# A GNN layer followed by a mixture of 64 experts: LayerNorm steps reordered, routing ranks by a scan and bf16 products, the table of slots built in bf16 ahead of the shared expert's outputs

### What is the reference?

```python
x = x + _L0_gnn_ref(_layernorm(x), edge_index, ...)
xt = _layernorm(x)
scores = sigmoid(xt @ Wg.T + bg)
w, idx = top_k(scores, 2);  w = w / w.sum(-1)
nx = layernorm without scale of xt
h  = silu(nx @ (gamma_e*W1_e) + b1p_e) * (nx @ (gamma_e*W3_e) + b3p_e)   # for each chosen expert e
y  = sum over the two experts of w * (h @ W2_e + b2_e)
nxs = nx * gs + bs
hs = silu(nxs @ Ws1 + bs1) * (nxs @ Ws3 + bs3)                           # the shared expert
z  = hs @ Ws2 + bs2
x  = x + y + z
```

### What was edited?

On VectorE, `gnn_sum` of a step now stands ahead of `x1_scale` of the group two steps back. The ten additions become one `tensor_tensor_scan` over hits that lie expert by expert; hits, running sums, triangle and ones are bf16 (four small operations, `rank_masks`, prepare the bf16 constants), and the triangle has 1 subtracted. The ranks are cut by experts (48 and 16) where they were cut by tiles.

The one-hots are bf16. The payload of a slot no longer contains the tile's number; ScalarE adds it by a second set of one-hots, `tile_hi`, scaled by 2 x 128 x t (nine operations), so the table is a sum of 20 + 18 bf16 products where it was 20 float32 products.

On TensorE, the ranks stand behind the first half of `shared_up(0)` and ahead of its second half; the table of slots stands ahead of `shared_down(0)` and `shared_down(1)`; `shared_up(2)` waits for less; and the second half of `shared_up(3)` leaves the place ahead of the loop for `aside` of step 0. The products go to other banks of PSUM (`UP_BANKS`) and wait for other readers (`UP_FREE`). On VectorE, `shared_hidden(0)` and the pieces behind it move back by one place each.

```diff
+    BESIDE = {0: (("half", 3),), 2: (("up", 4),), 3: (("cw", 0), ("cw", 1)), 4: (("up", 5),), 5: (("cw", 2),), 6: (("down", 3),),
...
+    UP_BANKS = ((4, 5), (1, 2), (4, 5), (3, 5), (1, 7), (1, 7))
+    UP_FREE = ((0, 0), (0, 0), (1, 1), (0, 3), (4, 4), (5, 5))
...
                 else:
+                    if n == 1:
+                        act.wait_ge(s("route_step"), 2)
+                        for t in range(1, NT):
+                            o = act.activation(tile_hi[:, 2 * t:2 * t + 2, :], tile1h[:, 2 * t:2 * t + 2, :], ACT.Identity,
+                                               scale=2.0 * P * t)
+                        o.then_inc(s("tile_hi"), 1)
                     for m in range(M):
                         shared_gate(M * n + m)
...
-            shared_up(0)
-
-            pe.wait_ge(s("before_done"), 1)
-            for t0, t1 in ((0, 8), (8, NT)):
-                o = ps[:, 6 + t0 // 8, 0:(t1 - t0) * NEX]
-                pe.matmul(o, tri[:, :], hits[:, t0:t1, :].rearrange("p t e -> p (t e)"), start=True, stop=False)
-                pe.matmul(o, ones[:, :], before[:, t0:t1, :].rearrange("p t e -> p (t e)"), start=False, stop=True)
-            pe.matmul(ps[:, 7, 2 * NEX:3 * NEX], ones[:, :], before[:, NT, :], start=True, stop=True).then_inc(s("pe_rank"), 1)
+            shared_half(0, 0)
+
+            pe.wait_ge(s("lg_read"), NT)
+            pe.wait_ge(s("route_step"), 1)
+            for n, (e0, e1) in enumerate(RANKS):
+                o = ps[:, 6 + n, 0:(e1 - e0) * NT]
+                pe.matmul(o, tri_b[:, :], hits[:, e0:e1, :].rearrange("p e t -> p (e t)"), start=True, stop=False)
+                pe.matmul(o, ones_b[:, :], upto[:, e0:e1, :].rearrange("p e t -> p (e t)"), start=False, stop=True)
+            pe.matmul(ps[:, 7, 3 * NEX:4 * NEX], ones_b[:, :], upto[:, :, NT - 1], start=True, stop=True).then_inc(s("pe_rank"), 1)
+            shared_half(0, 1)
             shared_up(1)
             shared_up(2)
-            pe.wait_ge(s("lg_read"), NT)
+
+            pe.wait_ge(s("route_step"), 3)
+            for k in range(2 * NT):
+                pe.matmul(ps[:, 0, 0:NCOL], rank1h[:, k, :], tile_lo[:, k, :], start=(k == 0), stop=False)
+            pe.wait_ge(s("tile_hi"), 1)
+            for k in range(2, 2 * NT):
+                o = pe.matmul(ps[:, 0, 0:NCOL], rank1h[:, k, :], tile_hi[:, k, :], start=False, stop=(k == 2 * NT - 1))
+            o.then_inc(s("pe_slots"), 1)
             pe.wait_ge(s("hs_done"), M)
             shared_down(0, SPARE[1])
             shared_down(1, SPARE[0])
...
-            shared_up(3)
+            shared_half(3, 0)
...
             for step in range(G + 4):
+                if step < G:
+                    gnn_sum(step)
                 if 0 <= step - 2 < G:
                     x1_scale(step - 2)
-                if step < G:
-                    gnn_sum(step)
...
-            v.memset(before[:, 0, :], 0.0)
-            link(v.tensor_tensor(hits[:, :, :], oh[:, :, 0, :], oh[:, :, 1, :], ALU.add))
-            for t in range(NT):
-                link(v.tensor_tensor(before[:, t + 1, :], before[:, t, :], hits[:, t, :], ALU.add))
-            v.nop().then_inc(s("before_done"), 1)
-            shared_hidden(0)
+            link(v.tensor_tensor(hits[:, :, :], oh[:, :, 0, :].rearrange("p t e -> p e t"), oh[:, :, 1, :].rearrange("p t e -> p e t"), ALU.add))
+            link(v.tensor_tensor_scan(upto.rearrange("p e t -> p (e t)"), within.rearrange("p e t -> p (e t)"),
+                                      hits.rearrange("p e t -> p (e t)"), 0.0, ALU.mult, ALU.add))
+            v.nop().then_inc(s("route_step"), 1)
             v.wait_ge(s("pe_rank"), 1)
...
-            shared_hidden(1)
+            shared_hidden(0)
             v.wait_ge(s("nx_out"), 16 * NT)
             v.wait_ge(s("pe_nxT"), NT)
...
+            link(v.tensor_tensor(tile1h[:, :, :], iota_b[:, 0:NCOL].unsqueeze(1).to_broadcast([P, 2 * NT, NCOL]),
+                                 tile_b[:, :].unsqueeze(2).to_broadcast([P, 2 * NT, NCOL]), ALU.is_equal))
+            v.nop().then_inc(s("route_step"), 1)
+            v.tensor_tensor(rank1h[:, :, :], iota_b[:, :].unsqueeze(1).to_broadcast([P, 2 * NT, P]),
+                            rank_b[:, :].unsqueeze(2).to_broadcast([P, 2 * NT, P]), ALU.is_equal)
+            v.tensor_tensor(tile_lo[:, :, :], tile1h[:, :, :], pay_b[:, :].unsqueeze(2).to_broadcast([P, 2 * NT, NCOL]),
+                            ALU.mult).then_inc(s("route_step"), 1)
+            shared_hidden(1)
```

More of the change, by code:

```diff
@@ L326, in gnn_moe_kernel @@
         onehots = Carver(nxb[:, :, :].rearrange("p t d -> p (t d)"), NT * D)
-        rank1h = onehots([P, 2 * NT, P])
-        tile1h = onehots([P, 2 * NT, NCOL])
+        rank1h = onehots([P, 2 * NT, P], BF16)
+        tile1h = onehots([P, 2 * NT, NCOL], BF16)
+        tile_lo = onehots([P, 2 * NT, NCOL], BF16)
+        tile_hi = onehots([P, 2 * NT, NCOL], BF16)
+        iota_b = onehots([P, P], BF16)
+        rank_b = onehots([P, 2 * NT], BF16)
+        tile_b = onehots([P, 2 * NT], BF16)
+        pay_b = onehots([P, 2 * NT], BF16)
         lg = router([P, NT, NEX])
@@ L332, in gnn_moe_kernel @@
         tmp = router([P, NT, 2, NEX])
-        hits = router([P, NT, NEX])
-        before = router([P, NT + 1, NEX])
+        hits = router([P, NEX, NT], BF16)
+        upto = router([P, NEX, NT], BF16)
+        within = router([P, NEX, NT], BF16)
+        tri_b = router([P, P], BF16)
+        ones_b = router([P, P], BF16)
         eidx = sb("eidx", [P, NT, 2])
@@ L996, in logits, with shared_half @@
                 o.then_inc(s("pe_lg"), 1)
-            def shared_up(k):
+            def shared_half(k, w):
                 n, m = k // M, k % M
@@ L1038, in _ @@
             shared_down(1, SPARE[0])
-            pe.wait_ge(s("onehots"), 1)
-            for k in range(2 * NT):
-                o = pe.matmul(ps[:, 0, 0:NCOL], rank1h[:, k, :], tile1h[:, k, :], start=(k == 0), stop=(k == 2 * NT - 1))
-            o.then_inc(s("pe_slots"), 1)
-            shared_up(3)
+            shared_half(3, 0)
             def aside(j):
-                for name, count in (("zh_added", DOWN0 + beside(j, "down")), ("hs_done", 4 + beside(j, "up")),
+                for name, count in (("zh_added", DOWN0 + beside(j, "down")), ("hs_done", 3 + beside(j, "half") + beside(j, "up")),
                                     ("cwT_done", beside(j, "cw"))):
@@ L1054, in aside @@
                         shared_up(k)
+                    elif kind == "half":
+                        shared_half(k, 1)
                     elif kind == "down":
@@ L1566, in bias_low, with rank_masks @@
                 link(v.tensor_copy(bt[low_rows, :, :], bst[low_rows, :, :]))
+            def rank_masks():
+                v.wait_ge(s("tri_done"), 5)
+                v.tensor_scalar(tri_b[:, :], tri[:, :], -1.0, None, ALU.add)
+                v.tensor_copy(ones_b[:, :], ones[:, :])
+                link(v.memset(within[:, :, :], 1.0))
+                v.memset(within[:, :, 0:1], 0.0)
             G = len(LNG)
             for step in range(G + 4):
+                if step < G:
+                    gnn_sum(step)
                 if 0 <= step - 2 < G:
                     x1_scale(step - 2)
-                if step < G:
-                    gnn_sum(step)
                 if 0 <= step - 1 < G:
```

62 lines of the change are left out of this document (32 added, 30 removed).

### What did one profiled run look like?

How to read it: one execution, slowest core, us unless ns; L and a number is a source line. 1 busy time by engine, 2 the same in 40 slices (tenths; PEclk the granted TensorE clock), 3 DMA queues, 4 the chain that set the end, 5 groups by cost and what they waited for, 6 DMA issues and landing times. The chain is left out here.

```text
span 748.0 us, 9448 instructions
## 1 busy us (share of the span) xinstructions
PE 612.7 (82%) x3091; PEld 297.1 (40%) x3091; DVE 486.6 (65%) x950; ACT 234.5 (31%) x575; POOL 263.0 (35%) x281
## 2 busy tenths in 40 slices
PE   2979996534999999999089999999999999998940
PEld 2645665522333333333077453443333333332310
DVE  5886778897999999998777745533233333332307
ACT  1563554514755443435276210111111111111110
POOL 3000005775777777778400011222222222222210
PEclk9898998655999999999655999999999999998985
DMA  8433667866779977795721007999999999999929
GB/s 258 122 82 100 158 157 240 252 182 174 209 211 336 361 227 211 212 371 177 273 85 56 1 19 276 397 379 409 414 414 412 409 414 411 380 379 414 364 79 364
DMA packets 68135, 194.30 MB, mean 260 GB/s; under 512 B 14539, under 2 KB 15621, under 8 KB 68086
## 3 DMA queue, kind: packets, MB, share of 16 engines
q1 hardware_dynamic: 37270, 100.70, 37.2%
q0 software_dynamic: 19600, 56.41, 23.9%
q10 hardware_dynamic: 11216, 36.58, 12.6%
HBM read 184.31 MB, written 16.58 MB: 269 GB/s over the span
## 5 line engine op out<-in xcount | busy, mean ns | idle before, releaser
L599 POOL DMA_INDIRECT y_rows<-nxb,slot_tab x33 | 34.3, 1040 | 193.1 <-ACT nxb L784 191.2
L1711 DVE TENSOR_TENSOR nxb<-ps,nxb 128x256 f32<-128x256 f32 (+1 forms) x33 | 14.0, 424 | 134.3 <-PE ps L1075 73.1
L569 POOL DMA_INDIRECT nxb<-h_rows,srcx x50 | 47.5, 951 | 128.8 <-DMA h_rows<-ring 108.9
L1075 PE MATMUL ps<-arena,nxb 128*64 128x512 f32 x352 | 82.1, 609 | 0.0
L569 POOL DMA_INDIRECT ring<-h_rows,srcx x74 | 71.0, 960 | 23.5 <-issue 20.7
L969 PE MATMUL ps<-ring,edge 128*128 128x512 f32 x148 | 67.3, 603 | 7.4 <-issue 6.8
L825 PE MATMUL ps<-ident,nxb 128*128 128x128 f32 (+1 forms) x248 | 49.5, 321 | 20.3 <-ACT nxb L731 19.7
L825 PEld LDWEIGHTS ps<-ident,nxb 128*128 128x128 f32 (+1 forms) x248 | 39.2, 207 | 65.2 <-issue 57.7
L1088 PE MATMUL ps<-arena,nxb 128*64 128x512 f32 x260 | 63.9, 604 | 0.9 <-DVE nxb L1714 0.9
L1445 DVE TENSOR_TENSOR xn<-ps,xn 128x512 f32 x88 | 60.9, 692 | 2.4 <-PE ps L969 1.5
L781 ACT ACTIVATE nxb<-ps 128x256 f32<-128x256 f32 (+1 forms) x33 | 12.7, 384 | 155.5 <-PE ps L1075 155.5
(11 more groups left out here) (300 smaller groups left out, 1047.0 us busy)
## 6 DMA issues: line engine op xcount, KB each, us to landing
arena<-in_L_ffn_W_dram SPq DMA_DIRECT2D x47, 1024.0 KB, 12.4
arena<-in_L_ffn_W_dram ACTq DMA_DIRECT2D x29, 1024.0 KB, 10.4
edge<-in_L_ffn_W_dram SPq DMA_DIRECT2D x20, 1024.0 KB, 12.6
arena<-edge_keys SPq DMA_DIRECT2D x22, 320.0 KB
ring<-y_rows SPq DMA_DIRECT2D x9, 512.0 KB, 6.9
ring<-edge_keys SPq DMA_DIRECT2D x10, 320.0 KB
h_rows<-ring SPq DMA_DIRECT2D x10, 256.0 KB, 2.0
nx_rows<-nxb SPq DMA_DIRECT2D x10, 256.0 KB, 2.0
```

Of the source, the lines that this page charges most:

```text
L569: pool.indirect_dma_start(out=slot(k), out_offset=None, in_=h_d[:, :], in_offset=bass.IndirectOffsetOnAxis(ap=srcx[:, k:k + 1], axis=0)).t ...
L599: pool.indirect_dma_start(out=y_d[:, :], out_offset=bass.IndirectOffsetOnAxis(ap=at, axis=0), in_=yo[:, u, :], in_offset=None, bounds_chec ...
L1075: o = pe.matmul(ps[c, 2 + k, :], xgT[:, k, a, c], w13[b][:, x, :, a, :], start=False, stop=(a == A - 1), skip_group_check=True)
```

### What were the times without the change?

| | |
|---|---|
| median of 3 runs | 751.66 us (750.05 to 753.65) |
| profiled execution, its own time | 749.77 us |
| its span | 748.0 us |
| TensorE matmuls busy | 612.7 us, 82% of the span |
| VectorE busy | 486.6 us, 65% |
| ScalarE, GpSimd busy | 234.5 us, 263.0 us |
| moved by DMA | 194.30 MB, mean 260 GB/s |

### Did it help?

New time over old: 0.9885, so faster.

The changed kernel takes 741.77 us (median of 6 runs, 740.28 to 744.42) where the kernel before takes 750.41 us beside it (6 runs, 748.88 to 753.65): a ratio of 0.9885, interval 0.9857 to 0.9912, that is 8.6 us less, with 6.6 to 10.7 as bounds. The profiled execution took 740.28 us, its span is 738.5 us.

What follows compares the result with a forecast made beforehand. TensorE's path to the first `up`, which releases the experts' weight stream, was taken as the bound; -3.85 - 8.2 + 2.1 = -9.95 us gave 739.8 profiled, 741.7 us as median, range 738 to 745.5.

Steps and rivals of the forecast that it cites:

- Normalisation reordered: Normalisation: statistics fit into VectorE's wait for ScalarE's roots, -3.85 us; bounds -4.0 and -2.5.
- rival that normalisation gains little: Normalisation: ScalarE becomes the limit, four groups lose 3 us of the gain, 744.7 us; chance 0.07.
- (1): Ahead of the first `up`: the second half of `shared_up(3)` leaves this place, -3.46 us.
- (2): Routing on TensorE: the ranks become bf16 products, -1.65 us, or -0.95 if still at half clock.
- no wait: Ranks behind the first half of `shared_up(0)`: TensorE needn't wait for VectorE; at most 0.4 us if the clock rises sooner.
- rival of the clock's earlier rise: Shared expert's first products: TensorE's clock rising earlier made the gain; named with the experiments, without a chance.
- (3): Table of slots on TensorE: 38 bf16 products replace 20 float32 ones, -2.8 us; at worst -0.2.
- (4): Waits up to the first `up`: VectorE level with TensorE's 40 instructions, two waits go, -0.3 us in all.
- rival that VectorE takes the chain: Routing: strided rank reads out of PSUM and the table's ScalarE operations add time, 743 to 744.5 us; chance 0.13.
- Step 0: Loop's first step: gets the moved half, 3.46 us, of which idle time hides 1.39, so +2.1 us.
- The stream follows: Expert loop: weight stream from step 1 on lies 10 us sooner; the rival that it doesn't, 748 to 752, chance 0.05.
- The clock stays down: Behind the first half of `shared_up(0)`: rival that 40 instructions run at half clock, +17.3 us, 759; chance 0.03.

Runs made afterwards that it cites:

- second trace of before: The kernel before, unchanged, profiled a second time: 751.98 us in its one run.
- second trace of the changed kernel: The changed kernel run again, unchanged: 743.31 us (741.46 to 745.91), 0.9888 of the kernel before.
- late ranks: Changed kernel with the ranks' products behind both halves of shared_up(0) instead of between them: 747.56 us, 0.9921 of the kernel before.

### Why was the prediction right, and where it was not?

The forecast time, direction and mechanism held: 741.7 against 741.77. That the two times meet within 0.1 us is luck: the difference was forecast as 9.95 us and is 8.6 (6.6 to 10.7), and the median of before was 751.66 when the forecast was made and 750.41 beside the changed kernel. One step failed, that the ranks would not wait, and its cost was cancelled by the clock. By its steps:

**Normalisation reordered**, -3.85: F to L fell by 2.90 (2.8 forecast). The piece ahead of F fell by 1.25 (1.2 forecast): F comes 12.94 to 12.95 us behind the end of GpSimd's additions in the three traces with the old order, and 11.67 to 11.69 in the ten with the new one. That makes -4.15; the slip of 0.15 us in ScalarE's order did not come, and the bound of -4.0 was passed by as much. The rival that normalisation gains little has fallen.

**(1)** The half, -3.46: 3.41 us by eight more instructions, 3.44 by the half put back without the wait that came with it.

**(2)** The ranks, -1.65: from L to the point where ranks and 16 instructions are done it was 12.09 us and is 408.41 - 401.24 + 3.43 = 10.60, so -1.49. Two errors cancel here. The step "no wait" failed: the sum of the hits took 1.56 us, where the forecast had kept the 0.76 us of the same sum before (its row is in the last section), and the clock rose 3.3 us behind the first product and not 5.3, so TensorE was ready 0.8 us sooner and VectorE 0.7 us later than forecast, and the wait is 1.04 us. What was mis-sized is the wait (0 to 0.4 forecast); the sum survived because the early clock paid for it, which is luck. In the second trace of before, where the clock rose early too, the 12.09 us are 10.97, and the ranks' part is only -0.4. So the rival of the clock's earlier rise is worth up to 1.1 us of this term, and nothing of the others. The five products took 0.81 us (0.7 forecast).

**(3)** The table, -2.8: 1.41 us against 4.42, so -3.0.

**(4)** The waits. VectorE 425.56 - 408.41 = 17.15 us behind the ranks, TensorE's 40 instructions 17.17: level, as forecast, and the doubled one-hot shows that there is no slack. The three one-hots cost 1.66 + 2.83 + 1.65 = 6.14 us, 1.1 ns an element, where 5.9 were forecast; bf16 brought them nothing. By the Trainium skill (Vector Engine (DVE) Microarchitecture Reference, section 5.1, Performance modes) an operand that repeats one element keeps a two-source operation at one element a cycle; these rows agree with it. `tile_hi` on ScalarE took 2.0 us and was done ahead of `tile_lo`. The rest of L to W is -8.74 + 3.46 + 1.49 + 3.01 = -0.8, where -0.3 was forecast; 0.35 of it lies ahead of `up`, where the forecast had the 0.22 of the idle column. The rival that VectorE takes the chain came true ahead of the ranks (hits and scan) and was close behind them, but its price did not come: ranks out of PSUM with a stride cost 1.16 + 0.48 = 1.64 us, against 1.22 and 0.41 before.

**Step 0**, +2.1: W to T grew by 1.61. Of the half's 3.44 us 1.83 were hidden, where the forecast had 0.33 + 1.06 = 1.39 from the earlier trace rows. Those are idle times as recorded, and a product's record runs on while the next one may start: the first two of the ranks are recorded with 0.36 us each and start 0.20 apart. By the starts, four transposes hold up the next instruction by 0.59 us and two by 0.23 in the changed kernel; before, by 1.08 (453.49 - 452.41) and 1.57 (455.06 - 453.49). That is 0.49 + 1.34 = 1.83 us of idle time. So the mis-sized term is the idle time that the half could fill.

**Sum.** From the end of GpSimd's additions to T: -1.25 - 2.90 - 8.74 + 1.61 = -11.3 us in the first pair of traces, and -10.4 in the second, where the clock of before rose early too. Forecast -9.95. **The stream follows.** Up to the first read of the experts' results, counted in the same way, the gain is -10.6 and -11.0 us in the two pairs: T to that read takes 259.7 and 261.3 us before, 260.4 and 260.7 in the changed kernel. The summing behind it took 22.5 and 22.4 us before and 23.2 and 23.6 in the changed kernel, and 22.8 to 24.0 in the other kernels, so that at the end of the span -9.9 and -9.8 us are left. The runs' 8.6 and 8.4 also hold the graph part, which ends anywhere between 356 and 361 us. For a single edit of 3.4 us the end is less certain: the loads moved by all of it, the end of the span by 1.4 to 2.0. Over the thirteen rows of the table F to E grows by 0.9 us for each us of F to T (a straight line, standard error 0.12), with 1.3 us of scatter.

**The clock stays down** did not come: 0.50 ends inside the first half of `shared_up(0)`. It is a real price all the same, 1.4 and 1.65 us in the two kernels with a wait of 2.8 us.

### What carries over to other kernels?

When two engines work towards one point, write down both arrival times to a tenth before counting a gain: here they met at 425.56 and 425.58 us, and the two edits that delayed VectorE's side cost the whole delay, and a slow clock on top. Read an idle piece that other work is to fill from the starts of the instructions around it, and not from the idle column: here 1.83 us against 1.39. Move a wait-free piece of work (the statistics, eight products) into the idle time that the trace shows, and then look at what it used to cover: the table had to go ahead of `shared_down` because the gather lost eight instructions of cover. Compare traces from an event inside the stage, and first find an event that repeats.

### What was not expected of the hardware?

**Strides on VectorE.** Timeline of VectorE, kernel before, the sum of the hits:

```profile
408.12 0.76 DVE L1595 TENSOR_TENSOR xn<-xn 128x640 f32<-128x640 f32 x1
```

The same sum of 640 elements took 0.76 us there, in float32, read in rows of 64 and written in a row, 1.56 with both sources read with a stride of 128 float32 elements into bf16, and 3.00 read as before and written as bf16 with a stride of ten elements. How much of the 0.80 us between the first two is the stride and how much the bf16 output, no run separates.

**The clock falls in a wait or behind it.** In the kernel with the doubled one-hot TensorE waited 2.76 us, and the clock fell to 1.2 GHz before the wait was over (0.89 in 428 to 429) and rose past 432. With the late ranks it waited 2.86 us, the products up to 431 still ran at the full clock (1.00 in 430 to 431), and the clock was down from 431 to about 434.4. In and behind waits of 1.04, 1.76 and 2.32 us, in the changed kernel, with the table behind `shared_down` and with the hits' stride in writing, it stayed up. In the loop's later part, where `up` waits for its weights, the chain of the changed kernel shows the same price again (3.6 us is the usual length):

```profile
612.46 5.28 PE ps L1102 x16
...
646.62 5.28 PE ps L1102 x16
...
685.87 6.29 PE ps L1102 x16
```

The waits ahead of these were 1.25, 1.53 and 2.81 us, and the clock was granted at 0.50 in the windows 613 to 616, 647 to 650 and 685 to 691. Behind waits of 1.41 and 1.28 us, at 568.66 and 585.91, the same products took 3.65 us. So the length of one wait alone doesn't tell whether the clock falls. What these slow steps cost at the end, where the loads set the pace, no run shows.

**VectorE stood still for GpSimd.** Ahead of F, two operations of VectorE with two sources took 3.80 us in one trace of the changed kernel and 2.09 in the other. Timeline of VectorE, changed kernel, first trace:

```profile
359.43 3.80 DVE L1532 SCALAR_TENSOR_TENSOR xn<-xn,mv,arena 128x512 f32<-128x512 f32 x2
```

and of GpSimd in the same trace:

```profile
349.72 12.29 POOL L588 TENSOR_TENSOR x_sb<-x_sb,arena 128x512 f32<-128x512 f32 x10
```

VectorE in the second trace of the changed kernel:

```profile
363.68 2.09 DVE L1532 SCALAR_TENSOR_TENSOR xn<-xn,mv,arena 128x512 f32<-128x512 f32 x2
```

and GpSimd there:

```profile
352.29 12.27 POOL L588 TENSOR_TENSOR x_sb<-x_sb,arena 128x512 f32<-128x512 f32 x10
```

In the kernel before GpSimd has:

```profile
349.32 12.28 POOL L576 TENSOR_TENSOR x_sb<-x_sb,arena 128x512 f32<-128x512 f32 x10
```

GpSimd's additions end at 362.01 and 364.56 in the changed kernel, VectorE's pair at 363.23 and 365.77: 1.2 us behind them both times, whenever it began. So it is in all thirteen traces (1.20 to 1.22 us), while the pair took from 2.09 to 3.94 us; in later steps, with GpSimd idle, it takes 1.4. The Trainium skill (SBUF — State Buffer, Who interferes with whom) says that an operation of VectorE with two inputs in SBUF contends with a GpSimd operation that reads SBUF, and that the contention is an exclusive lock; these rows agree. That would explain why the start of normalisation was no good origin, and why its first step costs more than the others. The end of GpSimd's additions is a good one: F follows it by 374.54 - 361.60 = 12.94 us before and by 373.70 - 362.01 = 11.69 in the changed kernel, and in the other traces within 0.02 us of the one or the other. No run here moved GpSimd's additions away.
